# Scan layer: the product dt*x is made by VectorE behind its scans of slots 7 and 8, instead of by GpSimd in slots 6 and 7

**Trace summary.** One profiled execution on the slowest core, in us unless ns is written; L12 is line 12 of the kernel. 1 busy time (PEld: TensorE's weight loads), 2 busy tenths in 40 slices (PEclk: granted clock), 3 DMA queues, 4 the chain that ended last, 5 costly groups with the idle time before them and its releaser, 6 DMA issues. The chain is left out here.

```text
span 29325.3 us, 154457 instructions
## 1 busy us (share of the span) xinstructions
PE 20680.3 (71%) x40480; PEld 5440.4 (19%) x40480; DVE 22742.6 (78%) x11896; ACT 14208.0 (48%) x17185; POOL 20738.0 (71%) x5029
## 2 busy tenths in 40 slices
PE   7778477784777837778477784777837778377783
PEld 1121111211112111121111211112111121111211
DVE  8969689696896967969679696896968969689696
ACT  5545255452554525545255452554525545255452
POOL 7949379493794937949379493794937949379493
PEclk8989689896898868989689886898968989689896
DMA  4525345253452534525345253452534525345253
GB/s 113 132 69 140 71 114 131 69 139 72 114 131 69 139 71 114 130 70 139 72 114 130 70 139 72 114 131 69 139 72 114 132 68 140 71 114 132 68 140 71
DMA packets 1062501, 3078.22 MB, mean 105 GB/s; under 512 B 325824, under 2 KB 344160, under 8 KB 1053168
## 3 DMA queue, kind: packets, MB, share of 16 engines
q1 hardware_dynamic: 1061616, 3068.35, 44.8%
HBM read 1275.36 MB, written 165.22 MB: 49 GB/s over the span
## 5 line engine op out<-in xcount | busy, mean ns | idle before, releaser
L727 DVE TENSOR_TENSOR_SCAN arena<-ps,arena 128x1024 f32<-128x1024 f32 x6144 | 13933.6, 2317 | 577.5 <-ACT ps L653 247.3
L567 PE MATMUL ps<-arena,scan_consts 128*32 128x512 f32 x24576 | 11913.5, 647 | 3035.9 <-POOL arena L764 3034.3
L764 POOL TENSOR_TENSOR arena<-arena 128x2048 f32<-128x2048 f32 x3072 | 13847.4, 4548 | 0.0
L653 ACT ACTIVATE ps<-arena 128x1024 f32<-128x1024 f32 x6144 | 6796.4, 1108 | 5475.0 <-DVE arena L727 5462.1
L710 DVE TENSOR_TENSOR arena<-ps,arena 128x2048 f32<-128x2048 f32 x2048 | 4678.5, 2284 | 1239.5 <-ACT ps L638 1229.8
L567 PEld LDWEIGHTS ps<-arena,scan_consts 128*32 128x32 f32 x24576 | 2612.0, 118 | 12662.5 <-issue 7582.4
L756 POOL TENSOR_TENSOR arena<-arena 128x2048 f32<-128x2048 f32 x1024 | 4657.0, 4548 | 317.1 <-DMA arena<-arena 258.0
L744 POOL TENSOR_TENSOR arena<-arena,xs 96x1024 f32<-96x1024 f32 x512 | 1346.5, 2631 | 2477.3 <-ACT arena L623 2477.3
L551 PE MATMUL ps<-xs,arena 96*128 96x512 f32 (+1 forms) x4096 | 2814.7, 837 | 318.0 <-DVE arena L710 285.7
L638 ACT ACTIVATE ps<-arena 128x1024 f32<-128x1024 f32 x2048 | 2081.3, 1016 | 443.9 <-DMA arena<-arena 387.8
L561 PE MATMUL ps<-ys,scan_consts 96*96 96x512 f32 x2048 | 1458.1, 841 | 849.8 <-ACT ys L668 849.8
(11 more groups left out here) (112 smaller groups left out, 12296.7 us busy)
## 6 DMA issues: line engine op xcount, KB each, us to landing
arena<-arena SPq DMA_DIRECT2D x3072, 512.0 KB, 8.8
arena<-rows_scratch SPq DMA_DIRECT2D x2048, 512.0 KB, 4.9
rows_scratch<-arena SPq DMA_DIRECT2D x256, 128.0 KB, 6.3
gate_scratch<-arena SPq DMA_DIRECT2D x64, 384.0 KB, 3.4
arena<-gate_scratch SPq DMA_DIRECT2D x64, 384.0 KB, 5.8
xs<-x_in SPq DMA_DIRECT2D x8, 3072.0 KB, 23.5
out<-arena SPq DMA_DIRECT2D x64, 384.0 KB, 3.0
fold_scratch<-arena SPq DMA_DIRECT2D x8, 2916.0 KB, 16.5
```

The source lines that it names most:

```text
L567: mm = pe.matmul(ps[32 * q:32 * q + 32, YBANK + half, :], state_sum, ring[:, P % RING, u, half * T:(half + 1) * T], start=False, stop=r == ...
L653: act.activation(decay_bank(U), dt_rep[:, dt_slot[g], :], ACT.Exp, scale=neg_a[:, col:col + 1])\
L727: v.tensor_tensor_scan(state, flip(decay_bank(U), k), state, 0.0 if first else carry[:, p, u:u + 1], ALU.mult, ALU.add).then_inc(S.h_made, 1)
L764: pool.tensor_tensor(ring[:, P % RING], ring[:, P % RING], c_rep[:, 2 * n:2 * n + 2, :], ALU.mult)\
```

**Timings so far.**

| what | value |
|---|---|
| time, median of 3 runs | 29318.18 us (29316.59 to 29324.33) |
| profiled execution: its own time; span | 29327.25 us; 29325.3 us |
| VectorE busy | 22742.6 us (78%) |
| GpSimd busy | 20738.0 us (71%) |
| TensorE matmul busy | 20680.3 us (71%) |
| ScalarE busy | 14208.0 us (48%) |

**Task.**

```python
x_dbl = einsum('kdc,bkcl->bkdl', x_proj_w, xs)          # xs: 4 directions of the image
dts, Bs, Cs = split(x_dbl)
dt = softplus(einsum('kcr,bkrl->bkcl', dt_proj_w, dts) + dt_proj_b)
A = -exp(A_log)
def step(h, inp):
    dt_t, B_t, C_t, x_t = inp
    h = h * exp(dt_t[..., None] * A[None]) + (dt_t * x_t)[..., None] * B_t[:, :, None, :]
    return h, einsum('bkcn,bkn->bkc', h, C_t)
_, ys = lax.scan(step, h0, (dt, Bs, Cs, xs))
```

**Change tried.** The function that multiplies dt by x moves from GpSimd's program to VectorE's. It has the same operation, operands, waits and signal. Both products of the first step are made ahead of VectorE's first u. Those of the next step come behind the scans of slots 7 and 8; before, GpSimd made them in its slots 6 and 7, behind the product with C of the slot before.

```diff
             @block.vector
...
+                def times_x(s, h):
+                    v.wait_ge(S.dt_made, s + 1)
+                    if s:
+                        for q in range(3):
+                            v.wait_ge(dx_loaded[q], 16 * (2 * (s - 1) + h + 1))
+                    v.tensor_tensor(as_rows(dx[:, h, :]), as_rows(dt[:, h, :]), px(xs[:, h, :], s), ALU.mult)\
+                        .then_inc(S.dx_made, 1)
+
+                times_x(0, 0)
+                times_x(0, 1)
                 make_u(0)
                 for P in range(LAST):
+                    s, p, h, r = pair_of_step(P)
                     if P + 1 < LAST and ON_VECTOR[(P + 1) % 6]:
                         make_u(P + 1)
                     make_h(2 * P)
                     make_h(2 * P + 1)
+                    if p in (7, 8) and s + 1 < NSTEP:
+                        times_x(s + 1, p - 7)
 
             @block.gpsimd
             def _(pool):
-                def times_x(s, h):
-                    pool.wait_ge(S.dt_made, s + 1)
-                    if s:
-                        for q in range(3):
-                            pool.wait_ge(dx_loaded[q], 16 * (2 * (s - 1) + h + 1))
-                    pool.tensor_tensor(as_rows(dx[:, h, :]), as_rows(dt[:, h, :]), px(xs[:, h, :], s), ALU.mult)\
-                        .then_inc(S.dx_made, 1)
...
-                for h in range(2):
-                    times_x(0, h)
                 make_u(2)
                 for P in range(LAST):
                     s, p, h, r = pair_of_step(P)
                     if P:
                         times_c(P - 1)
-                    if p in (6, 7) and s + 1 < NSTEP:
-                        times_x(s + 1, p - 6)
                     if r in (0, 5):
                         make_u(P + 3)
```

**Predicted.** GpSimd was taken as the bound at 77.5 us a step, then VectorE at 75.1: 610 us won, less about 130 us of waits and a little for strides, plus gains at scan starts, about -500 us to 28820 us (28640 to 29080).

**Effect.** Run time went up by 4.1%.

The kernel after takes 30511.79 us (median of 4 runs, 30505.6 to 30515.37), against 29318.56 us before (median of 4 runs as well): a ratio of 1.0406, 95% interval 1.0388 to 1.0424, or 1193 us slower. Over the 256 steps of the scans that is 4.7 us a step.

What follows compares the result with a forecast made beforehand.

Steps and rivals of the forecast that it cites:

- Which engine bounds: In the scans: GpSimd bounds before at 77.5 us a step; after the change VectorE bounds at 75.1 us.
- GpSimd's lateness passed on: VectorE's idle time in the scans, 577.5 + 1239.5 us, comes mostly from GpSimd running late, through TensorE and ScalarE.
- the decays behind the softplus: In the scans: waits that VectorE keeps, about 0.5 us a step, 130 us, set against the gain.
- What GpSimd gives up: In the scans: L744 leaves GpSimd, 1346.5 us or 5.3 us a step, leaving it 72.3 us.
- What VectorE's product costs: In each scan step: two 96x1024 products on VectorE, priced at 1.215 us from elsewhere, add 2.4 us.
- The way it could be slower: GpSimd's SBUF traffic holds VectorE's product to 4.5 us; 81.7 us a step, about 30400 us; slower given 0.05.
- The place of the products: Behind slots 7 and 8: no later than GpSimd's places were, so the spreading DMAs should start no later.
- The size of the gain without the exclusion: Whole kernel: about 500 us less, to 28820 us; chance of faster 0.91.
- a little: In the scans: an unsized allowance against the gain for directions that read x with a stride.

**Why the prediction was wrong.**

**The main cause.** VectorE's product of dt and x, both in SBUF, cannot run while a product of GpSimd runs; of the 237 products that took over 5 us, 133 also lost their turn at least once to GpSimd's next ready instruction. It took 4.93 us on average instead of 1.2 us, and up to 15.95 us. VectorE had become the bound, so all of this lay on the path. With one input of the same operation taken from PSUM it took 1.19 us and the kernel 28630 us; with both inputs in SBUF but GpSimd made to hold back for it, it took 1.81 us and the kernel 28929 us; the change as made took 30512 us, against about 29320 us before. So some 1600 us of the time after are this exclusion, and without it the change would have won about 400 us.

The Trainium skill, page "SBUF — State Buffer", section "Who interferes with whom", says that a VectorE instruction with two SBUF inputs contends with a GpSimd instruction that reads SBUF, since its second input comes over a read interface that the two engines share, and that one with at most one SBUF input, outside the 2-port modes, does not. The same page of the Trainium skill, section "Summary: rules for kernel authors", says that the second one to issue blocks fully until the first has finished. By these rules the variant with one input from PSUM had to be free and the change as made had to block, and both traces agree (1189 to 1195 ns against 1189 to 15953 ns).

**Which engine bounds: right.** The forecast had GpSimd as the bound before and VectorE after. GpSimd was busy 400.00 of 400 us before. After, it was busy 356.10 and VectorE 398.73. VectorE's idle time ahead of its scans and of the products that make their input u fell from 1817.0 to 282.0 us, or to 642.7 us with the 360.7 us ahead of its first products at the starts of the 16 scans, so it had indeed been GpSimd's lateness passed on, in the main, as the forecast took it. For the decays behind the softplus it had set 0.5 us a step of waits that VectorE keeps; 72.9 us ahead of the scans were left, 0.3 us a step.

**What GpSimd gives up: right in size.** It was to be rid of 5.3 us a step. Its 512 products of dt and x, 1346.5 us, left it, and nothing else of its work did.

**What VectorE's product costs: the step that failed.** The forecast added 2.4 us a step for two products, each priced at 1.215 us, from the same shape in another layer, where no GpSimd instruction ran beside any of its 64 executions. The sum with that price was VectorE 75.1 us a step. The measured price was 9.85 us a step for the pair, which makes 72.7 + 9.85 = 82.6 us against GpSimd's 77.5 us before: 5.1 us a step or some 1300 us by sums of durations, of which 1193 us were measured. (Records of back-to-back instructions overlap by up to 0.08 us, so sums of durations come out high.) A row gives the price of an operation only together with what the other engines did beside it, and there it was silent on the one thing that mattered: GpSimd's products beside it, with their operands in SBUF.

**The way it could be slower: named with nearly the right time, and given too little weight.** The forecast had as its strongest adverse case that the product is held up by GpSimd's SBUF traffic, takes 4.5 us, and makes the kernel about 30400 us; measured were 4.93 us and 30512 us. The cause that it named is the one found. That its size came so near is partly luck, as none of the 480 products inside the steps took 4.5 us: 243 took 1.2 to 2.2 us, 104 took 5.2 to 6.3 us and 133 took 10.1 to 16.0 us. A slower kernel had been given a chance of 0.05. In the trace of the kernel before, everything that VectorE did in the scans read one operand from PSUM, and none of it was slowed by a GpSimd that was hardly ever idle (the u took 2261 to 2294 ns, the scans 2261 to 2352 ns). That was no evidence for an operation with both inputs in SBUF; the scans had none.

**The place of the products: right, and not enough.** The forecast said that the DMAs which spread the products would start no later. Behind the scans of slots 7 and 8 they came in time: the idle time before VectorE's u with ScalarE's copy as its releaser fell from 1229.8 to 205.6 us. But it put 343 of the 480 products beside a GpSimd at work (the other 137 found it idle). Its backlog of ready instructions, more than the number of products, sets the stall: with only the second product moved and the first back on GpSimd, the one left took 13.5 us on average inside the steps (both together had taken 10.3 us) and the kernel 31309 us, slower than with both.

**The size of the gain without the exclusion: close.** The forecast of 28820 us lies between 28630 us (input from PSUM, no stride) and 28929 us (GpSimd holding back). The difference between these two, 298 us or 1.2 us a step, is about that between two products of 1.81 us and two of 1.19 us. In undisturbed products the stride of x makes 1.9 us out of 1.2 us; over the 240 products that have it this is some 165 us, an estimate from these two durations, where the forecast had put "a little". The rest is chiefly waits that were left when GpSimd held back.

**The stall reaches GpSimd too.** While VectorE waits it makes no states, so GpSimd drains what it has and then idles (2041.4 us ahead of its products with C, where there was none). In all 133 long waits VectorE got its turn only when GpSimd had run out. GpSimd's idle time is no loss of its own, as VectorE is the bound.

**Left open.** Which of the two gets a boundary is not settled. Products issued 0.05 to 0.08 us before GpSimd's next start sometimes went first (1.2 us) and sometimes waited out two more instructions (10.8 us). Some that came just after a GpSimd start got the next boundary (5.2 to 5.5 us), while others, issued at the start of a run or 1.52 us into it, lost every boundary in it. The Trainium skill, page "SBUF — State Buffer", section "Summary: rules for kernel authors", has the second one to issue blocked until the first finishes. Here 133 of 480 products waited out two or three GpSimd instructions, so the wait is not bounded by one, and the measurement decides.

**What to carry to other kernels.**

Before an elementwise operation moves to VectorE beside a busy GpSimd, look at where its inputs lie: here, with one in PSUM it ran at its own speed (1.19 us), with both in SBUF it took up to 15.95 us. If both must be in SBUF, put it where GpSimd is known to idle or let GpSimd wait for it: 718 us of such waits removed nearly 1600 us of stall. A price from another stage holds only if the same neighbours were at work there.

**What the runs showed of the hardware that was not expected.**

In 133 of 480 products VectorE's wait was not for one GpSimd instruction (4.5 us) but for two or three, until GpSimd ran out of ready work: 10.1 to 15.95 us for a product of 1.2 to 1.9 us. The profile books that wait as busy time of VectorE, so an engine shown 99.7% busy (398.73 of 400 us) was standing still for part of it; the spread of durations of a single shape (1189/1914/15953 ns) gave it away. The scans and the u, with one operand in PSUM, kept their mean durations within 2 ns (2317 to 2315 ns and 2284 to 2286 ns).
